# Gathers of an edge list continued past a full ring, by way of a buffer in DRAM, in the attention layers of a graph network

## The diff under test

The four-head layers now issue 92 gathers in the look-up and 26 in the softmax, 118 chunks in all. Chunks 72 to 117 go through the ring's last twelve places: SyncE (SP) writes each from there to a DRAM buffer, `early_rows`, and in the aggregation reads it back into places 0 to 45 as these come free. The first gather that waits in the aggregation is then that of chunk 118, for place 46. The one-head layer issues 45 in the look-up and 12 in the softmax. The 24 additions of POOL in the softmax become a matmul and one addition per head on DVE, and its two writes of `edge_aux` go to ACT and DVE. SP's loop over the pieces is unrolled.

```diff
+    PASS = 12
+    REACH = {H: (92, 118), 1: (45, 57)}
...
+    early_rows = nc.dram_tensor("early_rows", (SLOTS * P, F), fp32, kind="Internal").ap()
...
-        def gather(pool, ring, table, c):
-            pool.indirect_dma_start(out=ring[:, c % SLOTS, 0:F], out_offset=None, in_=table,
-                                    in_offset=bass.IndirectOffsetOnAxis(ap=gidx_d[:, c:c + 1], axis=0)).then_inc(row_in[c % SLOTS], 16)
...
+        def gather(pool, ring, table, c, place=None):
+            s = c % SLOTS if place is None else place
+            pool.indirect_dma_start(out=ring[:, s, 0:F], out_offset=None, in_=table,
+                                    in_offset=bass.IndirectOffsetOnAxis(ap=gidx_d[:, c:c + 1], axis=0)).then_inc(row_in[s], 16)
...
+        def early_gathers(pool, ring, table, order, put_out):
+            for c in order:
+                k = c - SLOTS
+                if k >= 0:
+                    if k >= PASS:
+                        pool.wait_ge(put_out[k % PASS], 16 * (k // PASS))
+                    gather(pool, ring, table, c, SLOTS - PASS + k % PASS)
+                else:
+                    r = c - (SLOTS - PASS)
+                    if r >= 0 and put_out:
+                        pool.wait_ge(put_out[r], 16 * len(range(r, order_early(H)[1], PASS)))
+                    gather(pool, ring, table, c)
+
+        def order_early(nh):
+            n = max(0, REACH[nh][1] - SLOTS)
+            if not n:
+                return list(range(REACH[nh][1])), 0
+            return list(range(SLOTS - PASS)) + list(range(SLOTS, SLOTS + n)) + list(range(SLOTS - PASS, SLOTS)), n
+
+        def put_early(sp, ring, k, put_out):
+            sp.wait_ge(row_in[SLOTS - PASS + k % PASS], landed[SLOTS + k])
+            sp.dma_start(early_rows[k * P:(k + 1) * P, :], ring[:, SLOTS - PASS + k % PASS, 0:F]).then_inc(put_out[k % PASS], 16)
...
# look_up
+                @block.gpsimd
+                def _(pool):
+                    early_gathers(pool, ring, table, order, put_out)
+
                 @block.sync
                 def _(sp):
...
+                    for n in range(PN):
+                        sp.wait_ge(src_product, per_piece * (n + 1))
+                        sp.dma_start(hot_s[:, n % RING, :], one_hots[0, n, :, :]).then_inc(src_in[n % RING], 16)
+                        for k in range(puts):
+                            if put_at[k] == n:
+                                put_early(sp, ring, k, put_out)
...
# edge_softmax
+                    for h in range(nh):
+                        last = nc.tensor.transpose(ps[4][0:NT - 1, h * P:(h + 1) * P], beyond[:, :, h], ident[:, :])
+                    last.then_inc(beyond_turned, 1)
+                    pe.wait_ge(beyond_put, 1)
+                    pe.wait_ge(rows_taken, 1)
+                    for h in range(nh):
+                        last = nc.tensor.matmul(ps[h][:, 0:C], beyond_t[:, h * P:(h + 1) * P], begin_c[:, :], start=True, stop=True)
...
+                    for h in range(nh):
+                        v.step(dve.tensor_tensor(at_dst[:, :, h], at_dst[:, :, h], ps[h][:, 0:C], ALU.add))
...
-                    for_begins(mybir.EngineType.Pool, add_beyond)
-                    pool.tensor_copy(edge_aux[:, :, 2 * nh], is_last[:, :]).then_inc(aux_made, 1)
...
+                    early_gathers(pool, ring, table, order_early(nh)[0][REACH[nh][0]:], put_out)
...
# aggregate_rows
+                early = max(0, begun - SLOTS)
+                TURN = 8
...
                     for c in range(begun, C):
                         if c >= SLOTS:
-                            pool.wait_ge(freed, c - SLOTS + 1)
+                            pool.wait_ge(freed, c - SLOTS - early + 1)
                         gather(pool, ring, table, c)
...
+                        if c < early:
+                            sp.wait_ge(put_out[c % PASS], 16 * (c // PASS + 1))
+                            if c >= TURN:
+                                sp.wait_ge(again_in[c % TURN], 16 * (c // TURN))
                         sp.wait_ge(product, used[c % 8] & 511)
-                        sp.sem_inc(freed, 1)
+                        if c < early:
+                            sp.nop(nofuse=True)
+                            sp.dma_start(ring[:, c, 0:F], early_rows[c * P:(c + 1) * P, :]).then_inc(again_in[c % TURN], 16)
+                        else:
+                            sp.sem_inc(freed, 1)
...
-                return aggregate_rows(acc, table, ring, nh=nh, aux=edge_aux, begun=SLOTS, finish=finish)
+                return aggregate_rows(acc, table, ring, nh=nh, aux=edge_aux, begun=REACH[nh][1], finish=finish, put_out=put_out)
```

More of the change, by code:

```diff
@@ L125, in gnn_kernel @@
         used_d = sb(top, "used_d", [1, C], i32)
-        begin_d = sb(top, "begin_d", [1, NT], i32)
+        begin_c = sb(top, "begin_c", [NT - 1, C], fp32)
         hot_tile = sb(top, "hot_tile", [NT, CX], bf16)
@@ L162, in gnn_kernel @@
         row_out = [top.enter_context(nc.semaphore(f"row_out{s}")) for s in range(S)]
-        layers_done = [0]
         with ExitStack() as ph, nc.Block() as block:
@@ L557, in _ @@
                     v.link(dve.tensor_copy(begins_i[:, :], begins[:, :]))
-                    v.step(dve.tensor_scalar(begin_d[:, :], begins_i[0:1, :], 7, None, ALU.logical_shift_right))
                     v.link(dve.tensor_scalar(begin_i[:, :], begins_i[:, :], 7, None, ALU.logical_shift_right))
@@ L652, in gnn_kernel @@
                 total = sb(st, "total", [P, 2, PW], fp32)
-                rank = sb(st, "rank", [P, CX], fp32)
+                rank = sb(st, "rank", [P, SC], fp32)
                 const_made = sem(st, "const_made")
@@ L715, in ranks_of @@
                         lo = k % 2 * NT * SC
-                        v.link(dve.tensor_reduce(rank[:, k * SC:(k + 1) * SC], place[:, lo:lo + NT * SC].rearrange("p (t c) -> p c t", c=SC), X, ALU.add))
-                        v.step(dve.tensor_copy(rank_i[:, k * SC:(k + 1) * SC], rank[:, k * SC:(k + 1) * SC]))
+                        v.link(dve.tensor_reduce(rank[:, :], place[:, lo:lo + NT * SC].rearrange("p (t c) -> p c t", c=SC), X, ALU.add))
+                        v.link(dve.tensor_copy(rank_i[:, k * SC:(k + 1) * SC], rank[:, :]))
                     done = 0
@@ L951, in dst_lists @@
                         v.link(dve.tensor_tensor(key_col[0:NB, :], key_col[0:NB, :], part[0:NB, :], ALU.subtract))
+                        v.step(dve.tensor_scalar(begin_c[:, :], iota_x[0:NB, 0:C], key_col[0:NB, 0:1], -1.0, ALU.subtract, ALU.is_equal))
                         v.step(dve.tensor_scalar(past[0:NB, 0:C], iota_x[0:NB, 0:C], key_col[0:NB, 0:1], -1.0, ALU.subtract, ALU.is_ge))
@@ L1296, in split @@
             v.link(dve.tensor_copy(parts[:, 2, :, :], rest[:, 1, :, :]))
[L1298 to L1306, removed]
@@ L1308, in gather @@
-        def gather(pool, ring, table, c):
-            pool.indirect_dma_start(out=ring[:, c % SLOTS, 0:F], out_offset=None, in_=table,
-                                    in_offset=bass.IndirectOffsetOnAxis(ap=gidx_d[:, c:c + 1], axis=0)).then_inc(row_in[c % SLOTS], 16)
-        def look_up(nh, at_src, at_dst, beyond, ring, table):
+        gathered = [0] * SLOTS
+        landed = {}
+        def gather(pool, ring, table, c, place=None):
+            s = c % SLOTS if place is None else place
+            pool.indirect_dma_start(out=ring[:, s, 0:F], out_offset=None, in_=table,
+                                    in_offset=bass.IndirectOffsetOnAxis(ap=gidx_d[:, c:c + 1], axis=0)).then_inc(row_in[s], 16)
+            gathered[s] += 1
+            landed[c] = 16 * gathered[s]
@@ L1318, in look_up @@
+        def look_up(nh, at_src, at_dst, beyond, ring, table, put_out):
             W = NT * nh
@@ L1362, in look_up @@
                 sv = sem(st, "dve_chain")
+                order, n_early = order_early(nh)
+                order = order[:REACH[nh][0]]
+                puts = len([c for c in order if c >= SLOTS])
+                put_at = [36 + k * 6 // 11 for k in range(puts)]
+                @block.gpsimd
+                def _(pool):
+                    early_gathers(pool, ring, table, order, put_out)
                 @block.sync
                 def _(sp):
[L1366 to L1372, removed]
+                    for n in range(PN):
[4 more added lines that the diff above has]
+                                put_early(sp, ring, k, put_out)
+                    for k in range(puts):
+                        if put_at[k] >= PN:
+                            put_early(sp, ring, k, put_out)
                 @block.scalar
@@ L1442, in _ @@
                     dve.wait_ge(src_summed, RING + PN * per_piece)
[L1444 to L1447, removed]
                 @block.tensor
@@ L1493, in _, with edge_softmax @@
                             destinations(i, r)
-        def edge_softmax(nh, at_src, at_dst, beyond, edge_aux):
+        def edge_softmax(nh, at_src, at_dst, beyond, edge_aux, ring, table, put_out):
```

(55 more changed lines are left out.)

## What the kernel has to compute

```python
def _gat_layer(x, src, dst, W, a_src, a_dst, b, heads, concat):   # edges and one self loop per node
    h = (x @ W).reshape(n, heads, -1)
    al_s = jnp.einsum('nhf,hf->nh', h, a_src)
    al_d = jnp.einsum('nhf,hf->nh', h, a_dst)
    e = jax.nn.leaky_relu(al_s[src] + al_d[dst], NEG_SLOPE)
    m = jax.lax.stop_gradient(jax.ops.segment_max(e, dst, num_segments=n))
    ex = jnp.exp(e - m[dst])
    denom = jax.ops.segment_sum(ex, dst, num_segments=n)
    alpha = ex / (denom[dst] + 1e-16)
    out = jax.ops.segment_sum(h[src] * alpha[:, :, None], dst, num_segments=n)
    out = out.reshape(n, -1) if concat else out.mean(axis=1)
    return out + b
...
h = jnp.maximum(_layernorm(x, axis=-1), 0.0)
x = x + _L0_gnn_ref(...)      # weighted sum over edges
h = jnp.maximum(_layernorm(x, axis=-1), 0.0)
x = x + _L1_gnn_ref(...)      # _gat_layer with 4 heads, elu, _gat_layer with 1 head
h = jnp.maximum(_layernorm(x, axis=-1), 0.0)
x = x + _L2_gnn_ref(...)      # keeps 32 of 256 features, mean over edges
h = jnp.maximum(_layernorm(x, axis=-1), 0.0)
x = x + _L3_gnn_ref(...)      # attention with 4 heads, relu
```

## Baseline

| | us |
|---|---|
| median of 3 executions | 3405.94 |
| lowest and highest | 3399.24 to 3408.83 |
| the profiled execution, timed | 3405.07 |
| its span in the profile | 3403.8 |
| POOL busy, with gathers L1309 in it | 2038.7, with 1488.7 in 1568 instructions |
| ACT busy, with the scaling L1842 in it | 1463.7, with 955.8 in 3528 instructions |
| PE busy, with the aggregation L1900 in it | 2157.7, with 1222.0 in 3328 instructions |
| DVE busy, with the adds L1882 in it | 2326.7, with 709.2 in 1664 instructions |
| TensorE clock granted on the mean | 0.811 of full speed |

### Its profile

The page is one execution under the profiler, slowest core; times in us unless marked ns, Lnnn a source line. Parts: engine busy times, 40 slices in busy tenths (PEclk is TensorE's granted clock), DMA queues, the critical chain, the costliest instruction groups (busy, mean ns, idle before and its releaser), DMA issues. The chain is left out here.

```text
span 3403.8 us, 58640 instructions
## 1 busy us (share of the span) xinstructions
PE 2157.7 (63%) x11420; PEld 1304.9 (38%) x11420; DVE 2326.7 (68%) x6583; ACT 1463.7 (43%) x5138; POOL 2038.7 (60%) x2210
## 2 busy tenths in 40 slices
PE   3555868767763777638266764577777667267773
PEld 2222545533652333317244332233333356233331
DVE  5763979769697776565477556955555569877656
ACT  2233434420425999853343433300000042399985
POOL 2567777750434777725677773277777634377773
PEclk9766989889886998866599786767677778699977
DMA  2044989875541333417233341033333345033343
GB/s 55 0 151 146 302 260 292 274 233 153 160 142 39 106 106 106 144 44 258 70 105 106 105 144 56 31 104 105 106 105 106 90 137 172 24 106 106 105 141 93
DMA packets 285026, 433.04 MB, mean 127 GB/s; under 512 B 56453, under 2 KB 221252, under 8 KB 284740
## 3 DMA queue, kind: packets, MB, share of 16 engines
q0 software_dynamic: 95232, 261.03, 25.0%
q1 hardware_dynamic: 161736, 146.25, 14.7%
q10 hardware_dynamic: 27772, 22.75, 2.1%
HBM read 345.00 MB, written 84.83 MB: 126 GB/s over the span
## 5 line engine op out<-in xcount | busy, mean ns | idle before, releaser
L1309 POOL DMA_INDIRECT ring<-table,gidx_d x1568 | 1488.7, 949 | 856.0 <-issue 354.3
L1900 PE MATMUL ps<-ring,hot 128*128 x3328 | 1222.0, 489 | 581.7 <-ACT ring L1842 204.7
L1882 DVE TENSOR_TENSOR acc<-acc,ps 128x265 f32 (+2 forms) x1664 | 709.2, 426 | 582.7 <-PE ps L1900 479.0
L1900 PEld LDWEIGHTS ps<-ring,hot 128*128 128x128 f32 x3328 | 644.4, 224 | 1159.0 <-issue 1106.7
L1842 ACT ACTIVATE ring<-ring,edge_aux 128x64 f32<-128x64 f32 (+1 forms) x3528 | 955.8, 353 | 275.0 <-DMA ring<-table,gidx_d 268.9
L872 POOL DMA_INDIRECT sent<-rows,rank_i x416 | 419.5, 1008 | 140.6 <-issue 92.3
L1863 DVE TENSOR_SCALAR hot<-iota,local_d 128x128 f32<-128x128 f32 x1664 | 377.4, 307 | 15.8 <-issue 15.8
L1114 PE MATMUL ps_a<-back,hot_a 128*128 128x256 f32 x1024 | 315.7, 409 | 113.4 <-DVE hot_a L1032 111.8
L1255 ACT ACTIVATE dev<-var 128x25 f32<-128x25 f32 x3 | 0.7, 225 | 697.1 <-DVE var L154 697.1
L1107 PE MATMUL ps_e<-parts,hot_e 128*128 x1176 | 216.2, 303 | 70.5 <-ACT rows L865 48.9
L1043 DVE TENSOR_TENSOR x_sb<-x_sb,ps_a 128x256 f32 x512 | 215.4, 421 | 45.8 <-PE ps_a L1114 34.8
(11 more groups left out here) (300 smaller groups left out, 1641.2 us busy)
## 6 DMA issues: line engine op xcount, KB each, us to landing
back<-sent SPq DMA_DIRECT2D x512, 130.0 KB
ring<-table,gidx_d POOLq DMA_INDIRECT x1568, 2.8
hot_s<-one_hots SPq DMA_DIRECT2D x147, 128.0 KB
hot_d<-one_hots ACTq DMA_DIRECT2D x147, 128.0 KB
low<-low_rows SPq DMA_DIRECT2D x98, 128.0 KB, 5.0
one_hots<-hot SPq DMA_DIRECT2D x98, 128.0 KB
ring<-table SPq DMA_DIRECT2D x3, 3200.0 KB
sent<-rows,rank_i POOLq DMA_INDIRECT x416
```

The source lines that it names most:

```text
L1309: pool.indirect_dma_start(out=ring[:, c % SLOTS, 0:F], out_offset=None, in_=table, in_offset=bass.IndirectOffsetOnAxis(ap=gidx_d[:, c:c + ...
L1882: dve.tensor_tensor(acc[:, bass.ds(t, 1), 0:W], acc[:, bass.ds(t, 1), 0:W], ps[n % B][:, 0:W].unsqueeze(1), ALU.add).then_inc(added, 1)
L1900: nc.tensor.matmul(ps[n % B][:, 0:W], hot[:, b % 2, n % STEP_C, :], ring[:, bass.ds(slots[n % B], 1), 0:W].rearrange("p o w -> p (o w)"), ...
```

## Timing with the edit

Change in run time: -1.6%.

The changed kernel takes 3351.35 us (3347.89 to 3355.33, four executions) against 3405.75 us before on the same chips: 54.4 us less, a ratio of 0.9843 (95% interval 0.9825 to 0.9861), which is clear of the spread of the executions. The profiled execution took 3347.89 us, with a span of 3346.7 us.

A forecast was written before the change was run, and what follows sets the result against it. The prediction took POOL's gathers to set the end of each four-head aggregation. Two four-head layers at 15.5 us (31 us) plus about 11 us in the one-head layer made 42 us gained: 3364 us, range 3342 to 3385.

The forecast's parts named there:

- forecast sum of 42 us: Whole kernel: 31 us gained in both four-head layers and about 11 us in the one-head layer, giving 3364 us.
- POOL's gathers end the four-head aggregation: Four-head aggregation: ACT needs 0.955 us a chunk, POOL 1.25 us a gather; ACT's 72-chunk lead runs out, so POOL sets the end.
- 46 gathers fewer take out 57.5 us, of which a pause of 44 us eats most: Four-head aggregation: 46 x 1.25 = 57.5 us saved, about 44 us lost while POOL waits for place 46; 13.5 us left a layer.
- 2 us a layer from the softmax without POOL's operations: Four-head softmax: taking POOL's operations out gives 2 us a layer, making 15.5 us a layer with the 13.5.
- The one-head layer gains 11 us: One-head layer: look-up 27 us sooner, 19 us given back in the aggregation, 3 us from no wait for the first product.
- the look-up, taken as 27 us shorter: One-head look-up, held open by POOL's last gathers: with 45 gathers it should end 27 us sooner.
- The give-back in the aggregation: One-head aggregation: 15 gathers moved there give back 19 us, less 3 us as POOL no longer waits for the first product.
- The way to a slower kernel: DRAM writes delay SP's one-hot loads, stretching both look-ups; read-backs delay place 46: 30 us a layer together, about 3424 us; slower 0.05.

## Looking back

### Why the prediction was right, and where its sum was short

The prediction said 3364 us, in 3342 to 3385, and faster; the kernel took 3351.35 against 3405.75 us. The main cause of the gain is that gathers went from the four-head aggregations, where POOL's gather stream sets the end, into time in which POOL had been idle, at a net 14 us a layer: with that alone taken back the kernel took 3379.5 us, 28.1 more. The profiles have 16.7 and 18.2 us for the two layers, with 0.9 us each from the softmax in them; the forecast had 15.5. The second part is the one-head layer, whose look-up POOL had held open; with its 72 early gathers put back alone the kernel took 3368.0 us, 16.7 more. The forecast sum of 42 us falls short of the 54.4 most in this term: by 8.8 us as the profiles have it, by 5.7 as that run has it.

**POOL's gathers end the four-head aggregation: right.** ACT needs 0.955 us for a chunk and POOL 1.261 for a gather (402.3 us for 319 intervals between gathers in the last layer), so ACT's lead of 72 chunks was used up after 262 chunks; with 118 chunks of lead it lasts 320.

**46 gathers fewer take out 57.5 us, of which a pause of 44 us eats most: right, and the better half of the forecast.** In the changed kernel POOL's first gather in the aggregation comes 46.0 us after the aggregation begins, where it had come after 3.2: a pause of 42.9 us more. From that gather to the last POOL needs 343.2 us where it had needed 402.3, 59.1 less. The difference is 16.2 us, for the predicted 13.5; the last aggregation as a whole is 16.4 us shorter. The ring has no more places than before, so the 46 chunks come back into it one by one as ACT, PE and DVE free places 0 to 45, and POOL has nothing that it may fill. With 46 gathers left out, spread as every seventh, so that POOL began at once and ACT never waited for a gather, the kernel took 3308.3 us, and ACT worked through all 392 chunks in 374.3 us. With the same 46 left out at the end of the list instead, it took 3354.1 us, about as much as the changed kernel: a pause at the end costs about what one at the start costs, because ACT takes the chunks in order and so has some 45 us of work with POOL idle either way. Sending 23 chunks through DRAM instead of 46 took 3370.1 us; its last aggregation, 401.3 us, lies in the middle between 392.8 with 46 and 408.7 with none, though by the medians it has only 9.4 of the 28.1 us that 46 give.

**2 us a layer from the softmax without POOL's operations: near, by other terms.** The softmax is 0.9 us shorter in both four-head layers. The look-up gives nothing that can be told from the spread: it is 0.9 us shorter in the last layer and 0.2 longer in the second (134.4 to 134.5). In the last softmax DVE's addition that had run beside POOL's multiplication fell from 4.60 to 1.79 us, but the four additions that came to DVE take 3.15 us where it had waited 1.61.

**The one-head layer gains 11 us: this term was mis-sized; it measured 19.8.** The step that failed is the look-up, taken as 27 us shorter, which measured 34.1. The prediction does not say how it came to 27; it fits DVE's wait of 34.29 us less the 7.3 us by which DVE's first operation of the softmax had followed POOL's last gather (1649.39 to 1656.71), as if those 7.3 us would now follow DVE's end. In the changed kernel that operation comes 1.64 us after DVE's own last one, and most of the 7.0 us behind POOL's last gather (1595.27 to 1602.24) lie under DVE's work. That is 5.7 of the about 7 us by which the step was too small; the rest is DVE's own look-up, which ended 61.3 us after the first gather where it had ended 62.8. The give-back in the aggregation was right: 15 us measured (405.0 before and 420.0 after, to the last gather), 16 predicted.

**The rest: not predicted, and its cause stays open.** The time to the first attention layer is 3.9 us shorter between the two profiles, but among kernels with the same code up to there it varies from 885.0 to 890.2 us, so it is not shown to be a gain. With 72 early gathers in all layers, so that only the other edits of the change stay, the kernel took 3398.7 us, 8.6 less than before. About 3 of these lie in the softmaxes. The change also edits the sorting of the edges ahead of the layers; which edit gives the other 6 was not tried.

**The way to a slower kernel did not occur.** It was that SP's writes to DRAM would hold up its loads of one-hots in the look-up, and the read-backs delay place 46, by 30 us a layer together. SP's writes to DRAM did not stretch the last look-up (134.2 us, 135.1 before), and place 46 came free at the pace of the products: 44 additions in ACT's first 46 us, 45 in 47 us before.

### What to carry to other kernels

When a producer slower than its consumer gets a longer lead through a spill buffer while the ring stays as large, it must pause until the spilled items have come back, so an item moved ahead is worth the producer's time for it less the pause that it causes, not the producer's full time: here 59.1/46 - 42.9/46 = 1.28 - 0.93 = 0.35 us. Look for such a pause at both ends of the list: in order, it cost here about the same at the start as at the end (3351.4 and 3354.1 us against 3308.3 without one). And where a block waits for all engines, give a producer in each block only as much work as the block lasts without it.

### What was not expected of the hardware

POOL's indirect gathers were held up by DVE's operations with two inputs in SBUF. Of the 26 gathers in the last softmax 12 took 1.5 to 1.95 us, against 0.94 to 1.03 for the others. Each of the 12 began while such an operation ran, in seven cases a scan, and ended 0.75 to 0.83 us after that operation's end, so its excess depends on how much of the operation was left. Two of them, with what they met (timelines of POOL and DVE):

```profile
2874.21 1.93 POOL L1306 DMA_INDIRECT ring<-table,gidx_d  x1 [0.30 <-issue]
...
2874.19 1.20 DVE L1595 TENSOR_TENSOR_SCAN run_f<-reset_f,rows 98x512 f32<-98x512 f32 x1
...
2899.01 1.63 POOL L1306 DMA_INDIRECT ring<-table,gidx_d  x1 [0.30 <-issue]
...
2898.03 1.79 DVE L1630 TENSOR_TENSOR at_src<-at_src,at_dst 128x1568 f32<-128x1568 f32 x1
```

The first ends at 2876.14, 0.75 us after its scan (2875.39), the second at 2900.64, 0.82 us after its addition (2899.82).

DVE's scans are not longer for it: 1.20 us, as in the kernel before. There, with POOL's multiplication beside it, it was DVE's addition that took longer (timelines of the kernel before and of the changed kernel):

```profile
2942.54 2.96 POOL L1613 TENSOR_TENSOR edge_aux<-after,is_last 128x1568 f32<-128x1568 f32 x1 [20.20 <-DVEq L1591]
...
2942.55 4.60 DVE L1593 TENSOR_TENSOR at_dst<-after,at_dst 128x1568 f32<-128x1568 f32 x1
```

```profile
2903.25 1.79 DVE L1637 TENSOR_TENSOR at_dst<-after,at_dst 128x1568 f32<-128x1568 f32 x1
```

The excess, 4.60 - 1.79 = 2.81 us, is close to POOL's 2.96 us. The Trainium skill, "SBUF — State Buffer", section "SBUF: two separate sides", says that VectorE and GpSimd take one pair of ports in turn, as an exclusive lock for a whole instruction, also where VectorE has two inputs in SBUF and GpSimd reads SBUF. By that rule DVE's addition, which began 0.01 us after POOL's instruction, would wait for about the whole of it, and the trace agrees with its 2.81 us. Here the longer gathers cost nothing: POOL ends the softmax's gathers at 2907.7 and DVE its last operation at 2910.6.
